# Combine: one 512-column matmul per chunk for the upper weights, with the bank's second half added on VectorE

**Profiler page.** One profiled execution on the slowest core, in us unless ns is written; L12 is line 12 of the kernel. 1 busy time (PEld: TensorE's weight loads), 2 busy tenths in 40 slices (PEclk: granted clock), 3 DMA queues, 4 the chain that ended last, 5 costly groups with the idle time before them and its releaser, 6 DMA issues. The chain is left out here.

```text
span 3156.3 us, 55007 instructions
## 1 busy us (share of the span) xinstructions
PE 2916.4 (92%) x20896; PEld 2048.5 (65%) x20896; DVE 2261.1 (72%) x3172; ACT 1442.3 (46%) x2420; POOL 766.8 (24%) x833
## 2 busy tenths in 40 slices
PE   8969999999999997799699999999999995999998
PEld 4633333333333332455588888888888885999998
DVE  8977777777777772488688878888878882555554
ACT  4533777777777776000123322323322322655564
POOL 4530212121121212354222222222222220010111
PEclk9976999999999999566799999999999998999999
DMA  6784545545454541565643333443333444665653
GB/s 213 265 223 63 96 83 87 91 79 101 77 94 85 86 75 39 178 194 159 177 101 90 93 88 88 103 108 93 90 88 88 107 104 160 213 208 200 208 209 107
DMA packets 364922, 395.41 MB, mean 125 GB/s; under 512 B 19537, under 2 KB 316882, under 8 KB 354258
## 3 DMA queue, kind: packets, MB, share of 16 engines
q1 hardware_dynamic: 364754, 393.15, 48.8%
HBM read 224.01 MB, written 168.30 MB: 124 GB/s over the span
## 5 line engine op out<-in xcount | busy, mean ns | idle before, releaser
L635 DVE TENSOR_REDUCE att_mx<-att_row_ps 128x1 f32<-128x1024 f32 (+7 forms) x768 | 710.5, 955 | 244.4 <-PE att_row_ps L701 232.4
L597 ACT ACTIVATE att_probs<-att_col_ps 128x512 f32<-128x512 f32 (+3 forms) x1536 | 674.0, 493 | 319.3 <-PE att_col_ps L723 307.0
L1229 PE MATMUL disp_ring<-moe_phi,moe_xfT 128*128 (+1 forms) x4096 | 485.3, 277 | 31.5 <-ACT disp_kept L1192 26.9
L1229 PEld LDWEIGHTS disp_ring<-moe_phi,moe_xfT 128*128 128x128 f32 x4096 | 478.5, 193 | 50.9 <-ACT disp_kept L1192 34.9
L698 PE MATMUL att_row_ps<-att_k,att_q 96*128 96x512 bf16 (+3 forms) x1536 | 454.6, 340 | 54.7 <-DMA att_k<-parts 25.4
L1216 POOL TENSOR_TENSOR disp_probs<-disp_probs,disp_inverse 128x1024 f32<-128x1024 f32 x128 | 301.1, 2352 | 794.7 <-DVE disp_inverse L1145 794.7
L1197 ACT ACTIVATE disp_probs<-disp_probs 128x1024 f32<-128x1024 f32 x128 | 135.3, 1057 | 739.2 <-DVE disp_probs L1129 739.2
L1243 PE MATMUL disp_slots_ps<-disp_xf,disp_probs 128*128 128x256 f32 x2048 | 465.1, 380 | 5.6 <-POOL disp_probs L1216 5.6
L723 PE MATMUL att_col_ps<-att_q,att_k 99*128 99x512 bf16 (+3 forms) x1536 | 450.6, 332 | 18.4 <-ACT att_probs L597 18.3
L1243 PEld LDWEIGHTS disp_slots_ps<-disp_xf,disp_probs 128*128 128x128 f32 x2048 | 380.6, 191 | 53.4 <-POOL disp_probs L1216 6.6
L723 PEld LDWEIGHTS att_col_ps<-att_q,att_k 99*128 99x128 bf16 x1536 | 141.8, 97 | 332.5 <-issue 223.4
(11 more groups left out here) (114 smaller groups left out, 3862.5 us busy)
## 6 DMA issues: line engine op xcount, KB each, us to landing
logits<-disp_kept SPq DMA_DIRECT2D x128, 512.0 KB, 5.0
comb_rows<-logits SPq DMA_DIRECT2D x64, 1024.0 KB, 5.1
parts<-qkv_parts SPq DMA_DIRECT2D x64, 384.0 KB, 2.8
att_q<-parts SPq DMA_DIRECT2D x192, 128.0 KB, 5.3
att_k<-parts SPq DMA_DIRECT2D x192, 128.0 KB, 7.8
v_ones<-qkv_v_ones SPq DMA_DIRECT2D x16, 1024.0 KB, 5.5
att_v<-v_ones SPq DMA_DIRECT2D x32, 512.0 KB, 10.5
att_T<-att_o_sb SPq DMA_DIRECT2D x32, 512.0 KB, 3.2
```

Source lines behind the costliest of these rows:

```text
L597: ins = act.activation(probs[i][:, h, 0:width], col_ps[slot][:, 0:width], ACT.Exp, scale=float(HD) ** -0.5)
L635: ins = dve.tensor_reduce(dst, src, AX.X, ALU.max)
L1229: ins = pe.matmul(ring[slot][:, b, :], xfT[:, e, b * S + t * P:b * S + (t + 1) * P], phi_sb[:, e, bass.ds(c * P, P)], start=(e == 0), stop ...
```

**Starting point.**

| what | value |
|---|---|
| profiled execution / its span | 3158.05 us / 3156.3 us |
| mean granted TensorE clock, whole span | 0.941 |
| PE, DVE, ACT busy, share of the span | 92%, 72%, 46% |
| L1584 `comb_o_ps` products, PE | 3 x 1,024 matmuls, 284 to 295 ns each |
| L1584 weight loads, PEld | 3 x 1,024 loads, 193 ns each |
| L1570 turning, PE | 1,024 matmuls, 134.2 us |
| L1516 DVE `comb_lo` | 128 of 1224 ns, after 217.2 us idle, released by ACT `comb_hi` |
| L1530 DVE on 128x256 f32 | 64 of 407 ns |
| L1461 ACT `comb_h` (copy out) | 64 of 473 ns |

**Computes.**

```python
logits = jnp.einsum('bmd,dnp->bmnp', x, phi)
combine = softmax(logits.reshape(bsz, m, n * p), axis=-1).reshape(bsz, m, n, p)
y = jnp.einsum('bnpd,nde->bnpe', slots, W) + b[None, :, None, :]
out = jnp.einsum('bnpd,bmnp->bmd', y, combine)
...
x = x + _layernorm(ffn)
```

**Modification.**

`y_hi` and `y_lo` become the two halves of one tile, so that a chunk's two parts lie side by side as 512 columns. The upper weights meet both in one matmul that fills the whole PSUM bank; the lower weights meet `y_hi` in a second one of 256 columns into the first half. The bank's second half then holds the sum of `hi*y_lo`. ScalarE copies the first half out as before, and a new VectorE operation per tile, `add_low`, adds the second half times the same inverse. `h_ready`, on which statistics, `invert` and TensorE wait, is now signalled by VectorE.

```diff
-        y_hi = [sb(f"y_hi{i}", [P, CHUNKS, E], F32R) for i in range(2)]
-        y_lo = [sb(f"y_lo{i}", [P, CHUNKS, E], F32R) for i in range(2)]
+        y_both = [sb(f"y_both{i}", [P, CHUNKS, 2, E], F32R) for i in range(2)]
...
                     act.activation(h[s][:, t % NT, :], o_ps[t % 2][:, 0:E], ACT.Copy, scale=inverse[:, t % NROW:t % NROW + 1]
-                                   ).then_inc(h_ready, 1)
+                                   ).then_inc(half_ready, 1)
...
+                def add_low(b, t):
+
+                    if t < 0:
+                        if isinstance(b, int) and b == 0:
+                            return
+                        b, t = b - 1, t + MT
+                    n = MT * b + t
+                    dve.wait_ge(half_ready, ONE + n + 1)
+                    part = h[t // NT][:, t % NT, :]
+                    dve.scalar_tensor_tensor(out=part, in0=o_ps[t % 2][:, E:2 * E], scalar=inverse[:, t % NROW:t % NROW + 1], in1=part,
+                                             op0=ALU.mult, op1=ALU.add).then_inc(h_ready, 1)
...
                         low(b, t, 0)
                         if t % NT == 1 and before:
                             statistics(u, s)
+                        add_low(b, t - 1)
                         low(b, t, 1)
...
                 batches(dve, body)
+                add_low(B - 1, MT - 1)
                 statistics(UNITS - 1, HALVES - 1)
...
-                        for p, q in ((hi, y_hi), (hi, y_lo), (lo, y_hi)):
-                            ins = pe.matmul(o_ps[t % 2][:, 0:E], p[s][:, c, :], q[k][:, at, :],
-                                            start=(at == 0 and p is hi and q is y_hi), stop=(at == CHUNKS - 1 and p is lo))
+                        pe.matmul(o_ps[t % 2][:, :], hi[s][:, c, :], y_both[k][:, at, :, :].rearrange("p i e -> p (i e)"),
+                                  start=(at == 0), stop=(at == CHUNKS - 1), skip_group_check=True)
+                        ins = pe.matmul(o_ps[t % 2][:, 0:E], lo[s][:, c, :], y_both[k][:, at, 0, :],
+                                        start=False, stop=(at == CHUNKS - 1), skip_group_check=True)
```

More of the change, by code:

```diff
@@ L1343, in combine @@
         x1_ready, o_stored = sems("x1_ready", HALVES), sems("o_stored", HALVES)
-        h_ready = sem("h_ready")
+        half_ready, h_ready = sem("half_ready"), sem("h_ready")
         ve_ready, rstd_ready, hn_ready, out_ready = sem("ve_ready"), sem("rstd_ready"), sem("hn_ready"), sem("out_ready")
@@ L1499, in split_y @@
                         dve.wait_ge(used, ONE + SIDES * MT * (b - 1))
-                    part = lambda a: a[k][:, g * GROUP:(g + 1) * GROUP, :]
-                    dve.tensor_copy(part(y_hi), y_raw[g % 2][:, :, :]).then_inc(y_hi_ready, 1)
+                    part = lambda i: y_both[k][:, g * GROUP:(g + 1) * GROUP, i, :]
+                    dve.tensor_copy(part(0), y_raw[g % 2][:, :, :]).then_inc(y_hi_ready, 1)
                     dve.wait_ge(y_hi_ready, ONE + r + 1)
-                    dve.tensor_tensor(part(y_lo), y_raw[g % 2][:, :, :], part(y_hi).bitcast(F32), ALU.subtract).then_inc(y_split, 1)
+                    dve.tensor_tensor(part(1), y_raw[g % 2][:, :, :], part(0).bitcast(F32), ALU.subtract).then_inc(y_split, 1)
+                def add_low(b, t):
[8 more added lines that the diff above has]
+                                             op0=ALU.mult, op1=ALU.add).then_inc(h_ready, 1)
                 def invert(b, t):
```

**Effect.** Run time stayed within half a per cent, down by 0.39%.

The changed kernel takes 3145.48 us (median of 6 runs, 3143.56 to 3150.49) against 3159.07 us for the kernel before (6 runs, 3155.05 to 3159.64). The ratio is 0.9961, with a 95% interval of 0.9948 to 0.9974: 13.6 us less, where 26 us less were forecast. The profiled execution took 3143.56 us, its span 3141.8 us, with a mean granted clock of 0.942.

What follows compares the result with a forecast made beforehand. The prediction took combine to be bound by TensorE: 0.333 us a chunk in place of 0.360, times 1,024, saves 28 us, less about 0.6 us at the end and perhaps 1 or 2 us. Likeliest 3132 us, range 3117 to 3147.

Steps and rivals of the forecast that it cites:

- That a short product takes 0.12 us because of its load, and would lose this under 512 columns: Combine, TensorE: loads pace 256-column products at 0.12 us, not columns (0.107); the lower load hides behind 512 columns.
- That 512 columns hold the array 0.213 us, with nothing beside them: Combine, merged upper matmul on TensorE: about 0.213 us a pass, read from one-pass 0.22 us and two-pass 0.43 us matmuls.
- the forecast 0.333: Combine, us per chunk on TensorE: 0.213 for 512 columns plus 0.12 for the lower matmul, in place of 0.360.
- The prediction's own counter-case: Combine: 13 ns are the data type's pace per column, nothing saved, lower weights late, 8 us: 3166 us; slower given 0.04.
- the main line: Combine: the load, not the columns, paces 256-column products, so merging saves 0.027 us a chunk, 28 us in all.
- That VectorE's extra work costs 1 or 2 us in the tiles with statistics and 0.6 us at the end: Combine, VectorE: 64 added passes fit its spare time; tighter order may give back 1 or 2 us, the last pass 0.6.

**Why the prediction was half right.**

The direction and the place were right, the size was not: 26 us were forecast, 13.6 us came. 3145.48 us lies inside the range of 3117 to 3147, near its edge.

**The cause of the gain.** Past the start of combine TensorE stands still only once, for 4.6 us before and 3.6 after (why, the profile does not show), so its time per chunk of 128 slots is nearly all of the time. Merging two 256-column matmuls in fp32r (the type of both operands here; 512 columns take 0.23 us in it, where plain f32 takes 0.43) into one of 512 took a chunk from 0.360 to 0.346 us; 1,024 chunks at 0.014 us are 14 us; the whole stage, to its last product, became 12.8 us shorter. Of the 14 ns, 10 are the merged matmul's (0.240 to 0.230) and 4 the lower one's, which follows it (0.120 to 0.116). With the merge alone undone, and VectorE's added pass kept, the kernel took 3159.38 us, a ratio of 1.0006 to the kernel before (0.9996 to 1.0016): the merge is the whole gain.

**That a short product takes 0.12 us because of its load, and would lose this under 512 columns.** This step was half right. With loads of 32 columns of weights in place of 128, the old 256-column products came 0.113 us apart in place of 0.120, and that kernel took 3140.76 us, where the kernel before took 3156.87. So about 7 of the 13 ns beyond the columns' 107 go with the load, or with the 32 partitions of output in place of 128 that come with it, and about 6 stay. The other half of the step came true: the lower matmul, with the whole next upper load beginning under it, was followed after 0.116 us, where 0.12 was forecast. The load as a floor showed only at a shorter stream: with the lower product cut to 128 columns the chunk kept 0.340 us, and with short loads as well it fell to 0.293 (one run each).

**That 512 columns hold the array 0.213 us, with nothing beside them.** This is the step that failed. It took the price from other types, bf16 matmuls of attention at 0.22 us and f32 ones of two passes at 0.43, and took half of the 0.43; the bf16 row it showed, at 0.22, would have given 0.340 us a chunk and a gain of 20 us on TensorE. The fp32r matmul of 512 columns comes every 0.233 us when it follows itself (seven in 1.63 us), and 0.231 with short loads. In the changed kernel's own timeline its distance to the next start reads 0.23 us, 17 ns over the forecast, and the lower matmul's is 4 ns under it. The missing 0.013 us a chunk (0.346 against the forecast 0.333), 1,024 times, is 13 us, the shortfall to within 1 us. The prediction's own counter-case, that the extra belongs to the data type per column, described this matmul better than the main line did: two short ones took 0.240, the long one 0.233.

The Trainium skill, in "TensorE: Matmul & The Clock Gate", section Back-to-back issue gap, gives, by its formula for matmuls taken by themselves, about 216 ns from start to start for 512 columns at the full clock, without naming a data type. The bf16 rows of attention agree (0.22 us); the fp32r matmul here does not (233 ns), and the measurement decides.

**That VectorE's extra work costs 1 or 2 us in the tiles with statistics and 0.6 us at the end.** The first part did not come: TensorE waited for `comb_lo` once, 11.8 us at the stage's start against 11.5 us before, and was busy for all of a steady 100 us. VectorE's 482 ns pass went into its idle time: of that stretch it worked 64.19 us, where it had worked 57.65. The second part came as forecast: from the start of TensorE's last product to the end of the span it is 12.1 us, where it had been 11.6, so 0.5 us.

**What stays open.** Why an fp32r matmul of 512 columns needs 20 ns beyond 213, and one of 256 with a short load only 6 beyond 107, was not found. For the 512 columns it isn't the load (0.231 us with a short one). It isn't the other engines' work or the DMA traffic either: near the end of the kernel after, five chunks over which VectorE, ScalarE, GpSimd and the DMA engines all stood still took 1.74 us, 0.348 each, like the others. The windows view, with the columns engine by engine as above (busy VectorE, ScalarE and GpSimd 0.00, clock 1.00, DMA 0.00), and the timeline:

```profile
3127.00:3128.73 1.73, 1.73 (x12) 1.52 (x11) 0.00 (x0) 0.00 (x0) 0.00 (x0) 1.00 0.00 0
```

```profile
3127.00 0.39 PE L1596 MATMUL comb_o_ps<-comb_y_both,comb_hi 128*128 128x512 f32 x1
...
3128.74 0.39 PE L1596 MATMUL comb_o_ps<-comb_y_both,comb_hi 128*128 128x512 f32 x1
```

The data type is what is left by comparison: fp32r here, bf16 in attention with 96 and 99 rows of weights in place of 128. No run changed the type and nothing else, so it is not shown as the cause.

**What to carry to other kernels.**

Take the price of a matmul from rows of its own data type: the same 512 columns came 0.22 us apart in bf16 and 0.23 in fp32r, and counting them at 0.213 promised twice the gain that came. A merge of two matmuls with the same weights saves the part of their time that is not columns, and only some of it: here 14 of a chunk's 40 ns (0.360 us for 768 columns that alone need 0.320), on an engine that all but never stood still. Put what it moves to another engine into that engine's idle time, as the 482 ns pass here was. Before counting on a shorter matmul, look at when its successor's load begins: with 128 columns to stream while the next whole load began, a chunk took 0.340 us, and with a short load 0.293.

**What the runs showed of the hardware that was not expected.**

At the lower clock the matmuls cost their columns and nothing more. The first products of the stage come right after TensorE's 11.8 us wait for `comb_lo`; here they are in the windows and timeline views of the kernel after:

```profile
2655.80:2661.00 5.20, 5.20 (x16) 4.43 (x17) 1.15 (x2) 0.00 (x0) 0.00 (x0) 0.50 0.51 208
```

```profile
2656.61 0.63 PE L1596 MATMUL comb_o_ps<-comb_y_both,comb_hi 128*128 128x512 f32 x1
2657.03 0.41 PE L1598 MATMUL comb_o_ps<-comb_y_both,comb_lo 128*128 128x256 f32 x1
2657.25 0.63 PE L1596 MATMUL comb_o_ps<-comb_y_both,comb_hi 128*128 128x512 f32 x1
```

With a granted clock of 0.50 (1.2 GHz) a chunk of 768 columns takes 0.64 us, which is 768 / 1.2. The kernel before takes the same 0.64 us there for its three matmuls, so at this clock the merge saves nothing:

```profile
2658.56 0.41 PE L1584 MATMUL comb_o_ps<-comb_y_hi,comb_hi 128*128 128x256 f32 x1
2658.77 0.41 PE L1584 MATMUL comb_o_ps<-comb_y_lo,comb_hi 128*128 128x256 f32 x1
2658.99 0.41 PE L1584 MATMUL comb_o_ps<-comb_y_hi,comb_lo 128*128 128x256 f32 x1
2659.20 0.41 PE L1584 MATMUL comb_o_ps<-comb_y_hi,comb_hi 128*128 128x256 f32 x1
```

The Trainium skill has the same rule for its matmuls in "TensorE: Matmul & The Clock Gate", section Back-to-back issue gap: columns over 1.2 GHz when the clock is low, and a few ns more when it is high. The trace agrees on the first, 0.64 us. On the second it shows fp32r to need more: 20 ns for 512 columns (0.233 us) and 6 for 256 with a short load (0.113), where the page's formula has 2.5.
